# Two DMA queues in place of one for the input loads of layer 2's first product

### What is the reference?

```python
x1 = einsum('nchw,oc->nohw', groupnorm(x), conv1_w)     # 192 -> 48 channels: the first product
x_0, x_05, x_1 = x1[:, :16], x1[:, 16:32], x1[:, 32:48]
x_0o  = c1x1(x_0, conv_0_w, conv_0_b)
Fre   = frft2d(x_05, 0.5)        # magnitude and phase, mixed by small convolutions
ifrft = abs(frft2d(Fre_out, -0.5))
fre   = rfft2(x_1)               # magnitude and phase, mixed by a 16x16 product
x_1o  = irfft2(...)
x = x + einsum('nchw,oc->nohw', concat([x_0o, ifrft, x_1o], axis=1), conv2_w)
```

### Which lines change?

Of the two loads of a round, the one into partitions 0 to 63 stays on SyncE. The one into partitions 64 to 127 is issued from ScalarE, as soon as ScalarE has seen the product of round i done and before it copies that product out. The first two loads of an image are issued from ScalarE ahead of image 0, and for the later images after the last group of magnitudes of the image before.

```diff
@@ -969,10 +969,7 @@
                     if i < 2:
                         need(sp, made, n * N_MIX)
                     need(sp, conv_made, n * ROUNDS + i - 1)
-                    for half in range(2):
-                        stripe = (i // 2) * 4 + half * 2 + i % 2
-                        sp.dma_start(xt[half * PC:(half + 1) * PC, i % 2, :, :],
-                                     x1v[n, stripe]).then_inc(x_in[i % 2], 16)
+                    sp.dma_start(xt[0:PC, i % 2, :, :], x1v[n, (i // 2) * 4 + i % 2]).then_inc(x_in[i % 2], 16)
@@ -1306,8 +1303,18 @@
+                def load_x1(n, i):
+
+                    if i < 2:
+                        need(act, made, n * N_MIX)
+                    need(act, conv_made, n * ROUNDS + i - 1)
+                    act.dma_start(xt[PC:2 * PC, i % 2, :, :],
+                                  x1v[n, (i // 2) * 4 + 2 + i % 2]).then_inc(x_in[i % 2], 16)
+
                 def move_conv1(n, i):
                     act.wait_ge(conv_made, n * ROUNDS + i + 1)
+                    if i + 2 < ROUNDS:
+                        load_x1(n, i + 2)
                     need(act, tr_made, n * ROUNDS + i - 1)
@@ -1375,6 +1382,8 @@
+                load_x1(0, 0)
+                load_x1(0, 1)
                 for n in range(NB + 1):
@@ -1398,6 +1407,9 @@
                             if i == last - 1 and g != R_DONE and g + 1 < len(F_GROUPS):
                                 for j in range(*F_GROUPS[g + 1]):
                                     root(n, j)
+                                if F_GROUPS[g + 1][1] == N_MIX and n + 1 < NB:
+                                    load_x1(n + 1, 0)
+                                    load_x1(n + 1, 1)
```

### What does the profiler show before the change?

One profiled execution on the slowest core, in us unless ns is written; L12 is line 12 of the kernel. 1 busy time (PEld: TensorE's weight loads), 2 busy tenths in 40 slices (PEclk: granted clock), 3 DMA queues, 4 the chain that ended last, 5 costly groups with the idle time before them and its releaser, 6 DMA issues. The chain is left out here.

```text
span 7901.9 us, 102252 instructions
## 1 busy us (share of the span) xinstructions
PE 6711.1 (85%) x38982; PEld 4136.8 (52%) x38982; DVE 4043.6 (51%) x7455; ACT 2398.8 (30%) x4658; POOL 590.8 (7%) x1070
## 2 busy tenths in 40 slices
PE   0899999999999569999888799878889978888765
PEld 0677777777777334554444454443544434454322
DVE  6678788788666316651354452163543144554222
ACT  0344444444444124432233222223222223222000
POOL 0000000000000010001010011100001100001111
PEclk9999999999999789999898899988989989899755
DMA  7989899899787670029463359653548933444677
GB/s 273 250 234 274 222 266 277 224 265 272 164 176 153 160 169 22 18 74 259 130 185 96 119 161 257 171 155 100 161 124 241 241 116 103 145 153 145 191 233 214
DMA packets 284468, 1420.95 MB, mean 180 GB/s; under 512 B 40532, under 2 KB 41332, under 8 KB 185588
## 3 DMA queue, kind: packets, MB, share of 16 engines
q1 hardware_dynamic: 196480, 960.32, 47.7%
q0 software_dynamic: 86720, 453.05, 16.9%
q10 hardware_dynamic: 820, 1.33, 0.0%
HBM read 911.23 MB, written 503.32 MB: 179 GB/s over the span
## 5 line engine op out<-in xcount | busy, mean ns | idle before, releaser
L435 PE MATMUL ps_y<-w_proj,x_tiles 64*128 64x192 f32 x12288 | 1144.8, 333 | 34.7 <-ACT x_tiles L503 31.7
L435 PEld LDWEIGHTS ps_y<-w_proj,x_tiles 64*128 64x128 f32 x12288 | 993.9, 188 | 97.5 <-issue 35.9
L1202 PE MATMUL ps<-branches,w_conv_low 48*128 48x256 f32 x2048 | 470.9, 545 | 624.5 <-DVE x_high L1548 538.5
L458 PEld LDWEIGHTS ps_o<-basis,z_basis 128*128 128x128 f32 x6144 | 737.7, 194 | 312.3 <-issue 310.1
L458 PE MATMUL ps_o<-basis,z_basis 128*128 128x128 f32 x6144 | 835.7, 287 | 2.4 <-DVE x_rows L552 2.4
L514 ACT ACTIVATE y_px<-ps_y 128x768 f32<-128x768 f32 x512 | 414.7, 810 | 1347.6 <-PE ps_y L435 1347.6
L1546 DVE TENSOR_TENSOR x_low<-ps,x_low 128x512 f32<-128x512 f32 x512 | 352.7, 689 | 714.6 <-PE ps L1203 714.6
L1202 PEld LDWEIGHTS ps<-branches,w_conv_low 48*128 48x128 f32 x2048 | 197.0, 234 | 939.7 <-DVE x_high L1548 615.4
L503 ACT ACTIVATE x_tiles<-x_rows,minus_mean 128x256 f32<-128x256 f32 x1536 | 662.5, 497 | 29.4 <-DMA x_rows<-x 29.4
L544 DVE TENSOR_TENSOR z_basis<-ps_z,gain 128x768 f32<-128x768 f32 x512 | 486.9, 951 | 345.0 <-PE ps_z L447 317.7
L1454 DVE TENSOR_TENSOR squares<-squares 128x256 f32<-128x256 f32 x196 | 83.2, 425 | 1080.0 <-ACT squares L1349 1080.0
(11 more groups left out here) (161 smaller groups left out, 7892.2 us busy)
## 6 DMA issues: line engine op xcount, KB each, us to landing
x_rows<-x SPq DMA_DIRECT2D x128, 1536.0 KB, 17.0
x<-x_rows SPq DMA_DIRECT2D x128, 1536.0 KB, 15.9
plane<-x SPq DMA_DIRECT2D x256, 768.0 KB, 11.3
stat_ring<-x POOLq DMA_DIRECT2D x96, 1536.0 KB, 15.0
x_low<-x SPq DMA_DIRECT2D x128, 1024.0 KB, 5.4
out<-x_low POOLq DMA_DIRECT2D x128, 1024.0 KB, 4.3
x_high<-x SPq DMA_DIRECT2D x256, 256.0 KB, 7.0
out<-x_high POOLq DMA_DIRECT2D x256, 256.0 KB, 5.1
```

The costliest lines, as they stand in the source:

```text
L435: ins = nc.tensor.matmul(y_ps[:, i, t * C:(t + 1) * C], xr[rows, slot, h, t * P:(t + 1) * P], k.w_proj[rows, n, h, :], start=(h == 0), sto ...
L458: ins = nc.tensor.matmul(out, z_sb[:, at % 2, at_z:at_z + P], k.basis[:, 1, :], start=True, stop=True)
L1202: mm(out_ps[:, half, 0:SIDE], k.w2_low[rows, :], br[rows, slot, at:at + SIDE], start=True, stop=True)
```

### How long did it take before?

| | |
|---|---|
| time, median of 3 runs | 7897.17 us (7886.09 to 7905.02) |
| the profiled execution's time | 7903.66 us |
| its span | 7901.9 us |
| TensorE (PE) busy | 6711.1 us, 85% |
| VectorE (DVE) busy | 4043.6 us, 51% |
| ScalarE (ACT) busy | 2398.8 us, 30% |
| granted TensorE clock, mean | 0.912 |
| hardware DMA queue q1 | 960.32 MB, 47.7% of 16 engines |
| software DMA queue q0 | 453.05 MB, 16.9% of 16 engines |

### What was expected?

It took the loads to set image 0's pace, with TensorE about 92% busy in images 1 to 3. Savings of 42 us and about 20 us sum to -62 us, giving 7832 us, range 7755 to 7900 us.

### Did it help?

Run time went down by 0.87%.

The changed kernel takes 7826.4 us (median of 4 runs, 7822.5 to 7832.7), the kernel before, in 4 runs beside it, 7895.1 us: a ratio of 0.9913, with a 95% interval from 0.9896 to 0.9931. The profiled executions have spans of 7901.9 and 7822.6 us, 79.3 us apart. The work is the same; what moved is the queue that carries half of the input loads.

A forecast was written before the change was run, and what follows sets the result against it.

The forecast's parts named there:

- the halves, one after the other, are slow rather than the DMA engines being out of work: Image 0's first product: loads into 64 partitions at a time give only 214 GB/s at a DMA share of 0.93.
- image 0's load rate rises to about 258 GB/s and saves 42 us: Image 0's first product: load rate rises from 214 to about 258 GB/s, 245 us become 203 us, 42 us saved.
- 119 us of waiting for loads lie in image 0's stretch: Image 0's first product: of 245 us, 119 us are TensorE idle time ending with the load of xt.
- in images 1 to 3 only about 20 of 60 us of waiting go: Product in images 1 to 3: of 3 x 20 us waited for loads, about 20 us go, DMA share being at 1.
- the gain by the clock in image 0: TensorE, idle for shorter times, keeps a higher granted clock than 0.83: a little more saved, no figure given.
- ScalarE's issues of 0.6 us stay hidden: Issues before ScalarE's 1.1 us copy: hidden in image 0 by the data wait, later by the inverse transforms' matmuls.
- The rival: Rate doesn't rise; 96 issues in images 1 to 3 at 0.6 us add 58 us, 7955 us; chance of slower 0.09.
- the sum of -62 us: Whole kernel: 42 us saved in image 0 plus about 20 us in images 1 to 3, giving 7832 us.

### Why was the prediction right on the time and wrong on the place?

The time came as predicted, 7826.4 us against 7832, but from other stretches than those it was expected from. The main cause of the gain is that loads into partitions 64 to 127 now travel, for a good part of the time, together with loads into partitions 0 to 63, in images 1 to 3: there the product's stretches, from the first to the last start of its matmuls, became 73.2 us shorter, of the 79.3 us between the two profiled executions.

Two further kernels show that it is the halves that count. In both, each half is cut into two loads of 32 partitions, one on each queue. With both queues on the same half at a time the kernel took 7900.9 us, like the kernel before; with one queue's order turned round, so that both halves are written at once, 7798.9 us. A single load of 128 partitions from SyncE's queue alone took 7764.6 us. With both halves on ScalarE's queue, one after the other, the kernel took 7933.6 us, so parting the input loads from the other loads of SyncE's queue gains nothing. Nor did contiguous reads from memory help (7913.3 us): it is where the loads write that limits them.

Point by point:

- **That the halves, one after the other, are slow rather than the DMA engines being out of work.** Right. Before, image 0 moved 218 GB/s in its stretch at a DMA share of 0.95; with one load of 128 partitions a round it moved 277 GB/s at 0.80. The Trainium skill gives a reason ("SBUF — State Buffer", Door 1: The DMA port swizzle): partitions 0 to 63 reach 8 of 16 ports and 64 to 127 the other 8, and it gives about 218 GB/s as the ceiling for 64 partitions. The trace agrees: in two short windows of image 0 in which packets of one half alone were in flight, the changed kernel moved 218 GB/s.
- **That image 0's load rate rises to about 258 GB/s and saves 42 us.** Wrong: the halves were taken to travel together as soon as they stood in two queues, and in image 0 they didn't. The rate went from 218 to 219 GB/s, and the stretch from 239.3 to 235.9 us. In image 0, where the input loads are nearly alone, the two queues took turns: packets of both were in flight together in only 27% of the stretch, against 61 to 67% in images 1 to 3. SyncE's half landed 7.3 us after its issue and ScalarE's 10.8 us after, and from 2690 us on every wait of TensorE for a load there ended with ScalarE's half. The size of the term was not the fault: with both halves written at once image 0 moved 249 GB/s (crossed order, 207 us) and 277 GB/s (one load of 128 partitions, 189 us). The Trainium skill says of two transfers to disjoint partition halves that they serialize and that one transfer of 128 partitions is better ("DMA: Bandwidth & Descriptors", Rules for kernel authors); image 0 agrees with it, images 1 to 3, which gained 21 to 26 us each, don't. Why the two queues take turns when little else is going on stays open.
- **That 119 us of waiting for loads lie in image 0's stretch.** Misread: 33.4 of them lie ahead of the product's first matmul, and 85.7 inside the stretch. The 42 us were worked out from the rates, so the sum didn't rest on it.
- **That in images 1 to 3 only about 20 of 60 us of waiting go, as the DMA share is already at 1.** Mis-sized: the three stretches shrank by 26.3, 25.5 and 21.4 us, 73.2 us together. The share of 1 was read as a limit, but slow packets fill it too: at a share of about 1 the engines moved 254 GB/s before and 279 GB/s after. In image 1 all 20.5 us of waiting for the input in front of the product's matmuls went. The matmuls themselves took 98.3 us before and 89.8 us after; the granted clock of the stretch rose from 0.96 to 0.99 of 2.4 GHz with the waits gone, which by an estimate from the spells at 1.2 GHz (20.5 us before, 6.8 us after) accounts for at most 7 of these 8.5 us. Longer waits for `w_f` gave back 3.3 us. The prediction had looked for the gain by the clock in image 0, where it stayed at 0.83.
- **That ScalarE's issues of 0.6 us stay hidden.** Right in images 1 to 3, as far as image 1 shows: there the product's matmuls never waited for ScalarE's copy. In image 0 these waits grew from 0.9 to 5.5 us, which took back nearly half of the 10.5 us by which the waits for loads had become shorter.
- **The rival: the rate doesn't rise, and 96 issues on ScalarE cost 58 us.** It didn't come about. With the rate taken away again (both queues on the same half, with twice as many issues on ScalarE) the kernel came out level with the kernel before, at 1.0003. With both halves issued from ScalarE it was 46 us slower than the kernel before; what share of that the issues have was not measured.

So the sum of -62 us met the measured -69 us by luck: a term of 42 us, of which 3.4 came, was made up for by one that was 53 us too small.

### What carries over to other kernels?

In this kernel a tile of 128 partitions was filled by loads of 64, one behind the other. Where the source allows it, fill such a tile by one load of 128 partitions (7764.6 us here); where it doesn't, cross the order of the halves on two queues, so that both are written for most of the time (7798.9 us). Moving half the loads to another queue pays only as far as the halves really overlap: compare their landing times, and look at which queue's packets are in flight. A DMA share near 1 with a low rate can mean slow packets, and here they got faster without a byte less.

### What was unexpected of the hardware?

Two queues with one half each, issued within 0.1 us of each other, gave 219 GB/s in image 0, where the same bytes in crossed loads of 32 partitions gave 249 and in one load of 128 partitions 277. Reading a contiguous run of 768 KB instead of 4 KB pieces that lie 256 KB apart made the input loads no faster (image 0: 250 us against 239, one run). And the loads of `w_f`, the input of the inverse transforms, profited more than the product's own input did: with one load of 128 partitions a round for the product, the loads of `w_f` in image 1 landed after 2.9 us, against 9.0 us in the kernel before, as the DMA views of the two show (before first; columns: KB each, median us to landing).

```profile
shared<-w_f SPq DMA_DIRECT2D x32, 256.0 KB, 9.0
```

```profile
shared<-w_f SPq DMA_DIRECT2D x32, 256.0 KB, 2.9
```
